# A mixture-of-experts block on one core: where the routing arithmetic of two-tile pairs is done

## The edit

The negative of the top logit is taken by a maximum over the logits that negates its result, instead of by a multiplication by -1 of the top value. The two products that make a row's weight move from VectorE to GpSimd (`weigh_rows`), in front of the pair's first dispatch. The choices of each pair keep a tile of their own, and TensorE sums those of earlier pairs into the ranks; VectorE's running count goes. The first half of pair 1's rows is dispatched ahead of `rsqrt2` of pair 2 and `normalise` of the last tile, the second half ahead of both `rsqrt2` of pair 3. The count for the second stage's tables has its own products behind the last ranks.

```diff
+            nc.gpsimd.memset(pick[:, :, 0, :, :], 0.0)
...
+            def weigh_rows(i):
+                gp.wait_ge(esinv_ready, i + 1)
+                if reuses_rows(i):
+                    gp.wait_ge(rows_out, i * 64)
+                    nc.gpsimd.tensor_tensor(row_dest, row_dest, pair_step[:, :, :], ALU.add)
+                gp.wait_ge(tg_ready, 1)
+                gp.wait_ge(e2_ready, i + 1)
+                steps.link(nc.gpsimd.tensor_tensor(share[:, :, :], e2[:, :, :], tg[:, 1:2].unsqueeze(2).to_broadcast([P, 2, 2]),
+                                                   ALU.mult))
+                nc.gpsimd.tensor_tensor(rows_of(i)[:, :, :, D + 1:D + 2].rearrange("p t k a -> p t (k a)"), share[:, :, :],
+                                        esinv[:, :].unsqueeze(2).to_broadcast([P, 2, 2]), ALU.mult).then_inc(weights_ready, 1)
             def dispatch(i, n):
                 if n == 0:
+                    weigh_rows(i)
                     gp.wait_ge(slots_ready, i + 1)
                     gp.wait_ge(row_copied, i + 1)
-                    if reuses_rows(i):
-                        gp.wait_ge(rows_out, i * 64)
-                        steps.did(nc.gpsimd.tensor_tensor(row_dest, row_dest, pair_step[:, :, :], ALU.add))
+                    gp.wait_ge(weights_ready, i + 1)
...
                 normalise(2 * i, 0)
+            dispatch(PAIR_TURNS - 3, 0)
             rsqrt2(PAIR_TURNS - 2)
             normalise(TILES - 1, 1)
-            dispatch(PAIR_TURNS - 3, 0)
+            dispatch(PAIR_TURNS - 3, 1)
             rsqrt2(PAIR_TURNS - 1, (0,))
-            dispatch(PAIR_TURNS - 3, 1)
             rsqrt2(PAIR_TURNS - 1, (1,))
...
                     last = nc.vector.max(MX[:, n, :], LG[:, n, :])
-                steps.link(last)
-                nc.vector.tensor_scalar(ntop[:, :], MX[:, :, 0], -1.0, None, ALU.mult).then_inc(ntop_ready, 1)
+                steps.did(last)
+                nc.vector.tensor_reduce(ntop[:, :], LG[:, :, :], AX_X, ALU.max, negate=True).then_inc(ntop_ready, 1)
+                steps.wait()
                 for n in range(2):
                     last = nc.vector.max_index(IX[:, n, :], MX[:, n, :], LG[:, n, :])
                 steps.link(last)
-                nc.vector.tensor_tensor(pick[:, :, :, :], iota4, IX[:, :, 0:2].unsqueeze(3).to_broadcast([P, 2, 2, E]),
+                nc.vector.tensor_tensor(pick[:, i, 1:3, :, :], iota4, IX[:, :, 0:2].unsqueeze(3).to_broadcast([P, 2, 2, E]),
                                         ALU.is_equal).then_inc(picks_ready, 1)
...
             def place(i):
                 dve.wait_ge(e2_ready, i + 1)
-                steps.link(nc.vector.reciprocal(esinv[:, :], esum[:, :]))
-                if reuses_rows(i):
-                    dve.wait_ge(rows_out, i * 64)
-                nc.vector.scalar_tensor_tensor(rows_of(i)[:, :, :, D + 1:D + 2].rearrange("p t k a -> p t (k a)"), e2[:, :, :],
-                                               tg[:, 1:2], esinv[:, :].unsqueeze(2).to_broadcast([P, 2, 2]), ALU.mult,
-                                               ALU.mult)
+                if from_(i, 1):
+                    dve.wait_ge(weights_ready, i)
+                nc.vector.reciprocal(esinv[:, :], esum[:, :]).then_inc(esinv_ready, 1)
...
-            def count_choices():
-                    steps.link(nc.vector.tensor_reduce(picked[:, :], pick[:, :, :, :].rearrange("p t k e -> p e t k"),
-                                                       mybir.AxisListType.XY, ALU.add))
-                    nc.vector.tensor_tensor(before[:, :], before[:, :], picked[:, :], ALU.add).then_inc(before_ready, 1)
...
             def ranks(i):
+                pe.wait_ge(ntop_ready, i + 1)
+                both = before[:, :].unsqueeze(1).to_broadcast([P, 2, E])
+                nc.tensor.matmul(rk, ones_b[:, :], both, start=True, stop=False)
+                for j in range(i):
+                    for n in range(2):
+                        for k in range(2):
+                            nc.tensor.matmul(rk, ones_b[:, :], pick[:, j, 1 + n, k, :].unsqueeze(1).to_broadcast([P, 2, E]),
+                                             start=False, stop=False)
+                pe.wait_ge(picks_ready, i + 1)
+                for k in range(2):
+                    nc.tensor.matmul(rk, ones_b[:, :], pick[:, i, 0:2, k, :], start=False, stop=False)
+                for k in range(2):
+                    last = nc.tensor.matmul(rk, lower_b[:, :], pick[:, i, 1:3, k, :], start=False, stop=k == 1)
                 last.then_inc(rank_ready, 1)
```

More of the change, by code:

```diff
@@ L173, in gated_block_kernel @@
         esinv = sb("esinv", [P, 2])
-        pick = sb("pick", [P, 2, 2, E], BF16)
-        picked = sb("picked", [P, E], BF16)
+        share = sb("share", [P, 2, 2])
+        pick = sb("pick", [P, TILES // 2, 3, 2, E], BF16)
         before = sb("before", [P, E], BF16)
         prod = sb("prod", [P, 2, 2, E])
-        slot = sb("slot", [P, 2, 2], U32)
-        last_slot = [sb(f"last_slot{n}", [P, 2, 2], U32) for n in range(2)]
+        slots = [sb(f"slot{n}", [P, 2, 2], U32) for n in range(TILES // 2)]
         T8u = sb("T8u", [1, E], U32)
@@ L222, in gated_block_kernel @@
                              for a, w in ((0, P), (256, E), (320, E)))
-        ct_ps = SC[0][0:1, 384:384 + E]
+        ct_ps = SC[1][0:1, 0:E]
         HP, DP = bank[4:6], bank[7]
@@ L258, in gated_block_kernel @@
         yT_ready, yT_copied, row_copied = sem("yT_ready"), sem("yT_copied"), sem("row_copied")
-        acc_read, before_ready = sem("acc_read"), sem("before_ready")
+        acc_read, weights_ready = sem("acc_read"), sem("weights_ready")
+        esinv_ready = sem("esinv_ready")
         logits_ready, ntop_ready, e2_ready = sem("logits_ready"), sem("ntop_ready"), sem("e2_ready")
@@ L262, in gated_block_kernel @@
         rows_out = sem("rows_out")
+        count_ready = sem("count_ready")
         tables_ready = sem("tables_ready")
@@ L304, in slot_of @@
         def slot_of(i):
-            return last_slot[i % 2] if has_own_rows(i) else slot
+            return slots[i]
         def reuses_rows(i):
@@ L620, in weigh_choices @@
                 if from_(i, 1):
-                    act.wait_ge(slots_ready, i)
+                    act.wait_ge(weights_ready, i)
                 for n in range(2):
@@ L857, in place @@
                 dve.wait_ge(e2_ready, i + 1)
-                steps.link(nc.vector.reciprocal(esinv[:, :], esum[:, :]))
-                if reuses_rows(i):
-                    dve.wait_ge(rows_out, i * 64)
-                nc.vector.scalar_tensor_tensor(rows_of(i)[:, :, :, D + 1:D + 2].rearrange("p t k a -> p t (k a)"), e2[:, :, :],
-                                               tg[:, 1:2], esinv[:, :].unsqueeze(2).to_broadcast([P, 2, 2]), ALU.mult,
-                                               ALU.mult)
+                if from_(i, 1):
+                    dve.wait_ge(weights_ready, i)
+                nc.vector.reciprocal(esinv[:, :], esum[:, :]).then_inc(esinv_ready, 1)
                 dve.wait_ge(rank_ready, i + 1)
-                steps.link(nc.vector.tensor_tensor(prod[:, :, :, :], pick[:, :, :, :],
+                steps.link(nc.vector.tensor_tensor(prod[:, :, :, :], pick[:, i, 1:3, :, :],
                                                    rk_ps[is_last(i)].unsqueeze(2).to_broadcast([P, 2, 2, E]), ALU.mult))
@@ L869, in place @@
                     nc.vector.tensor_reduce(slot_of(i)[:, :, :], prod[:, :, :, :], AX_X, ALU.add).then_inc(slots_ready, 1)
-            def count_choices():
-                with nc.allow_low_precision("counts are whole numbers up to 2 * TILES + CAP / P * E, exact in bf16"):
-                    steps.link(nc.vector.tensor_reduce(picked[:, :], pick[:, :, :, :].rearrange("p t k e -> p e t k"),
-                                                       mybir.AxisListType.XY, ALU.add))
-                    nc.vector.tensor_tensor(before[:, :], before[:, :], picked[:, :], ALU.add).then_inc(before_ready, 1)
             def pair_turn(i, begun=False):
@@ L896, in pair_turn @@
                     place(i - 2)
-                    count_choices()
             maxima(0, 0)
@@ L944, in _ @@
             place(PAIR_TURNS - 1)
+            dve.wait_ge(count_ready, 1)
             with nc.allow_low_precision("counts are whole numbers below 2^24"):
@@ L1172, in ranks @@
             def ranks(i):
[L1174 to L1177, removed]
+                rk = rk_ps[is_last(i)]
+                pe.wait_ge(ntop_ready, i + 1)
+                both = before[:, :].unsqueeze(1).to_broadcast([P, 2, E])
+                nc.tensor.matmul(rk, ones_b[:, :], both, start=True, stop=False)
+                for j in range(i):
                     for n in range(2):
@@ L1180, in ranks @@
                         for k in range(2):
[L1181 to L1189, removed]
@@ new lines, in ranks, with counts @@
+                last.then_inc(rank_ready, 1)
+            def counts():
```

(8 more changed lines are left out.)

## The program it belongs to

```python
logits = x @ gate_w + gate_b                       # 1024 tokens x 8 experts
probs = softmax(logits)
top_w, top_idx = top_k(probs, 2)
top_w = top_w / sum(top_w)                         # two weights per token
h = silu(einsum('td,edf->tef', x, w1)) * einsum('td,edf->tef', x, w3)
out = einsum('ted,te->td', einsum('tef,efd->ted', h, w2), combine)   # combine holds top_w
x = x + tanh(g_ffn) * out
```

## Where the time went without the edit

| | |
|---|---|
| time, median of 3 runs | 200.55 us (200.29 to 203.91) |
| span of the profiled execution | 201.2 us |
| busy TensorE matmul | 165.0 us (82%) |
| busy VectorE (DVE) | 103.8 us (52%) |
| busy ScalarE (ACT) | 106.6 us (53%) |
| busy GpSimd (POOL) | 86.9 us (43%) |
| loop of pair turns to the last dispatched row | about 54 to 113 us of the span |
| the 23 expert steps and the output | about 113 to 201 us |

### One profiled run, no edit

How to read it: one execution, slowest core, us unless ns; L and a number is a source line. 1 busy time by engine, 2 the same in 40 slices (tenths; PEclk the granted TensorE clock), 3 DMA queues, 4 the chain that set the end, 5 groups by cost and what they waited for, 6 DMA issues and landing times.

```text
span 201.2 us, 3816 instructions
## 1 busy us (share of the span) xinstructions
PE 165.0 (82%) x1092; PEld 144.3 (72%) x1093; DVE 103.8 (52%) x306; ACT 106.6 (53%) x292; POOL 86.9 (43%) x91
## 2 busy tenths in 40 slices
PE   6569699899999996977953689999999999999300
PEld 6449497699998985866933558998888788988200
DVE  1575916769757999999555021332232322332013
ACT  2256836975077886693541025666556466666200
POOL 4313892947404535865877101233133232333302
PEclk9958999999999999999995858999999999999955
DMA  5699999999980000100111120111111111110045
GB/s 164 171 345 391 339 177 188 187 180 122 196 254 5 0 0 0 30 30 2 43 40 53 49 57 0 43 46 40 39 53 42 31 40 35 48 35 0 3 153 159
DMA packets 23831, 19.04 MB, mean 95 GB/s; under 512 B 3158, under 2 KB 19955, under 8 KB 23814
## 3 DMA queue, kind: packets, MB, share of 16 engines
q1 hardware_dynamic: 22112, 16.63, 37.1%
q0 software_dynamic: 1248, 2.12, 3.4%
q10 hardware_dynamic: 453, 0.08, 0.2%
HBM read 11.45 MB, written 7.82 MB: 96 GB/s over the span
## 4 chain that ended last, share of the span: by engine, by line
PE 60%; DVE 17%; DMA 8%; issue 5%; POOL 4%; ACT 3%; DVEq 1%; ACTq 1%; SPq 0%; POOLq 0%
PE bank L1285 11%; PE bank L1002 10%; PE bank L1005 9%; PE bank L1003 8%; PE bank L1273 6%; PE bank L1222 4%; PE bank L1074 4%; PE bank L1148 3%; DMA gates<-in_g_ffn_dram 3%; POOL dispatched L466 3%; DVE nM L792 3%; DMA PR<-returned 2%; DVE PR L802 2%; DVE RS L808 2%; PE bank L1134 2%
## 5 line engine op out<-in xcount | busy, mean ns | idle before, releaser
L502 POOL DMA_INDIRECT returned<-WS x23 | 22.5, 978 | 56.7 <-ACT WS L682 56.7
L980 DVE TENSOR_TENSOR HC<-SG,bank 128x256 f32<-128x256 f32 x46 | 17.3, 417 | 48.5 <-ACT SG L666 42.5
L1285 PE MATMUL bank<-W,HC 128*128 x184 | 24.6, 276 | 0.8 <-ACT HC L672 0.8
L447 POOL TENSOR_TENSOR PR<-PR,RI 128x1232 f32<-128x1232 f32 (+1 forms) x8 | 17.5, 2188 | 17.7 <-DVE RI L810 17.6
L1285 PEld LDWEIGHTS bank<-W,HC 128*128 128x128 f32 x184 | 22.4, 191 | 3.5 <-issue 1.7
L1002 PE MATMUL bank<-W_hi,XT_hi 128*128 x46 | 21.4, 465 | 0.8 <-DVE XT_lo L969 0.8
L1148 PE MATMUL bank<-VO,early 128*128 128x128 f32 (+1 forms) x160 | 20.2, 276 | 0.0
L1148 PEld LDWEIGHTS bank<-VO,early 128*128 128x128 f32 (+1 forms) x160 | 18.9, 192 | 0.0
L1005 PE MATMUL bank<-W_lo,XT_hi 128*128 x46 | 18.8, 409 | 0.0
L1003 PE MATMUL bank<-W_hi,XT_lo 128*128 x46 | 18.7, 407 | 0.0
L597 ACT ACTIVATE early<-bank 128x384 f32<-128x384 f32 (+2 forms) x24 | 11.3, 490 | 13.6 <-PE bank L1134 13.0
(11 more groups left out here) (161 smaller groups left out, 361.5 us busy)
## 6 DMA issues: line engine op xcount, KB each, us to landing
dispatched<-padrow SPq DMA_DIRECT2D x1, 2340.0 KB, 33.6
dispatched<-padrow SPq DMA_DIRECT2D x1, 2275.0 KB, 19.0
W<-in_L_ffn_w_dram SPq DMA_DIRECT2D x2, 1024.0 KB, 10.1
WS<-dispatched SPq DMA_DIRECT2D x23, 65.0 KB, 1.8
WS<-in_L_ffn_w_dram SPq DMA_DIRECT2D x2, 512.0 KB, 6.4
VO<-in_L_ffn_w_dram SPq DMA_DIRECT2D x2, 512.0 KB, 11.0
PR<-returned SPq DMA_DIRECT2D x4, 256.0 KB, 3.5
X<-in_x_dram SPq DMA_DIRECT2D x2, 256.0 KB, 5.2
```

Source lines behind the costliest of these rows:

```text
L447: nc.gpsimd.tensor_tensor(v, v, RI[:, u, h0:H].unsqueeze(2).to_broadcast([P, H - h0, J]), ALU.mult).then_inc(probs_ready, 1)
L502: gp.indirect_dma_start(returned[:, :], bass.IndirectOffsetOnAxis(RT[:, k, D:D + 1].bitcast(U32), 0), YO[:, k, :], None, bounds_check=RETU ...
L980: nc.vector.tensor_tensor(HH[:, u, cs], SG[:, u, cs], UP[u][:, cs], ALU.mult).then_inc(he_ready, 1)
L1285: last = nc.tensor.matmul(DP[:, 0:D], HT[:, u, c, :], W2[:, bass.ds(e, 1), c * P:(c + 1) * P].rearrange("p a f -> p (a f)"), start=c == 0, ...
```

## A guess before measuring

Bound: VectorE's waits from about 63 to 92 us, GpSimd's dispatches from 102 us to the last row. Last tile 1.5 us earlier, less 1.1 us for weights: about 0.5 us, 200.0 us; predicted 199.9 us, between 198.3 and 201.4.

## Timing with the edit

Slower: a run takes 1.8% more time than it did.

The changed kernel took 203.98 us (median of 6 runs, 203.64 to 205.15) against 200.66 us before (6 runs, 199.75 to 203.91): ratio 1.0175, 95% interval 1.0132 to 1.0219. Beside more runs, 12 of the changed kernel (median 203.86 us) and 17 of the kernel before (202.66 us), the ratio was 1.008, interval 1.0044 to 1.0117. The change makes the kernel slower, by less than 2%; forecast were 199.9 us. The ratios leave out runs that lie more than 1.5% above the fastest of their kernel; the medians of all runs give 1.0165 and 1.0059.

A forecast was written before the change was run, and what follows sets the result against it.

The forecast's parts named there:

- VectorE is relieved in the loop: In the loop's turns, moving weights and counting off VectorE saves some 1.7 us a turn, 3.2 us by end of turn 3.
- the hold of the sign change: In the loop, GpSimd's normalisation stretched this VectorE operation to 1.51 us; `pick` would be held instead, freeing only 0.3 us.
- Little of it reaches the last tile: Behind the loop's gain, GpSimd gives much back; the last tile's attention comes only 1.5 us earlier.
- The shorter last `normalise`: On GpSimd, the last normalisation no longer collides with VectorE's share and falls from 1.73 to about 0.9 us.
- The price of the weights: In GpSimd's queue, each `weigh_rows` costs about 0.55 us with gaps; the two behind the last tile take back 1.1 us.
- The sum: Over the whole kernel, the gain at the last tile less the weights in the queue: about 0.5 us earlier, 200.0 us.
- The 88 us behind them are untouched: After GpSimd's dispatches of the last rows, the remaining 88 us of the kernel stay as they were.
- The way to the other side: GpSimd already the bound, loop gain eaten, queued weights costing 1.2 us or more: 201.7 us; no chance of its own given.
- the delayed `rsqrt2`: On GpSimd, pair 2's `rsqrt2` waits behind pair 1's first dispatch, about 2.5 us; in the slower case it eats the loop's gain.

## Review

### Why the forecast of 199.9 us was wrong

The measured outcome was 203.98 us against 200.66, later 203.86 against 202.66. Its main cause is the weight products in GpSimd's queue behind the loop. There GpSimd's dispatches are the bound, and two sets of weights made the way from the last tile's `rsqrt2` to the last dispatch 11.97 us long instead of 9.79. With the weights of the last two pairs put back on VectorE, and all else of the change kept, the kernel took 201.87 us, 2.1 us less, and the last dispatch came 1.9 us earlier. With nothing but the weights moved, in the kernel before, the last dispatch came 3.3 us later and the kernel took 205.27 us. Times of dispatches and variances are counted from the start of the second `normalise` in each trace (52.58 us before, 53.71 us after), as nothing changed holds that one up.

- **VectorE is relieved in the loop: right.** The forecast said that the weights and the count leave VectorE, that `pick` takes over the hold of the sign change, and that 3.2 us are won by the end of turn 3. `pick` was held for 2.30 us in turn 3, and the variance of pair 2 was started after 36.71 us instead of 39.38, 2.7 us earlier. The working has a slip: 1.4 us of weights and 0.5 us of counting are not 1.7 us a turn; the two counting operations took 0.20 and 0.16 us, with which 1.7 us is right.
- **Little of it reaches the last tile: right in kind, but the delay was put too small.** The forecast let pair 1's dispatch ahead of `rsqrt2` of pair 2 cost 2.5 us and put the last tile 1.5 us earlier. That `rsqrt2` started 3.3 us after its variance was there, and the last tile's came only 0.83 us earlier. The shorter last `normalise` was forecast well (0.9 us; measured 0.96). With pair 1's dispatches back behind that `normalise`, the last tile's `rsqrt2` came another 0.6 us earlier, and the kernel took 203.63 us: the order of GpSimd's work was not what mattered, its amount was.
- **The price of the weights: the step that failed.** The forecast priced a set of weights at 0.55 us, as two additions of 0.20 us and their gaps, and so 1.1 us for the two behind the loop. They cost 2.18 us. The products took 0.2 us each as forecast; unpriced was that the DMA behind them started 0.87 us after the second one. The set of pair 0, inside the loop, cost as much: from `rsqrt2` of that pair to the next `normalise` it took 4.69 us instead of 3.49. With the waits that stood between product and DMA moved ahead of the products the gap was 0.29 us, but that kernel took 203.83 us, as its last tile came later, at a lower clock in its trace.
- **The sum.** Forecast was an end 0.5 us earlier (1.5 less 1.1 us is 0.4, and 199.9 us lies 0.1 us below the stated sum). The last dispatch came 1.35 us later, a miss of about 1.8 us: 1.1 us is the price of the weights, 0.7 us the last tile.
- **"The 88 us behind them are untouched": not contradicted by the traces, though the clock there was left out.** From the first load of rows to the read of what came back it took 78.40 and 77.76 us in two traces of the changed kernel, and 78.98, 77.85 and 78.10 us in three of the kernel before. TensorE's empty products ahead of the expert steps began 1.1 us earlier and the rows landed later, which left TensorE idle for 3.45 and 3.98 us in front of those steps instead of 1.46 to 1.82 us; but the granted clock fell to half in the first steps of all five. With 26 empty products in place of 12, which cut the idling to 0.87 us, the changed kernel took 202.14 us in another comparison, 1.8 us less, of which its trace shows 0.4 to 1.1 us in the expert steps.
- **The way to the other side was named, and undersized.** It had GpSimd as the bound and weights of 1.2 us or more, for 201.7 us. The bound and the weights were the mechanism, at 2.18 us; the delayed `rsqrt2` left 0.8 us of the gain of the loop, where it was to eat all of it, and the clock was not in it.

What stays open: of the 3.3 us of the first comparison the queue explains 1.35. The rest is about what the kernel before gains in its shorter runs: the median of its 34 longer ones is 202.98 us, 0.9 to 1.0 us below the changed kernel. The 1.2 us between the medians of the later runs are close to the 1.35 us too, though the one median is of two groups. With the weights back on VectorE the kernel was still slower than the kernel before in the same comparison (201.87 against 200.82 us, ratio 1.0045, interval 1.0007 to 1.0083), with its last dispatch 0.5 us earlier. Why 22 of 56 runs of the kernel before were 2 us shorter than the rest, and none of 18 of the changed one, no trace shows, for no short run was profiled; the mean granted clocks of the runs overlap, 0.934 to 0.944 in the short ones and 0.922 to 0.937 in the others.

### What to carry to other kernels

Before work moves to an engine because that engine is idle on average, look at the stretch that the end of the kernel waits for: GpSimd was 43% busy, and yet in the last 12 us before the rows were out it was the bound: two sets of two products of 0.2 us cost 2.2 us there, while the 2.7 us won on VectorE earlier had shrunk to 0.8 us on the way. Price a small operation in an issuing engine's queue by the distance from the instruction before it to the one behind it, waits included, and not by its busy time. And compare the span of a profiled execution with the times beside it: 201.2 us of span stood beside a time of 200.55 us, though in the other runs a time lies 1.7 to 1.9 us above its span (205.15 and 203.3 us in one of them), so the profile was not of the run that gave the median.

### What the runs showed of the hardware

- A GpSimd product of 128 x 4 takes 0.20 us, but the indirect DMA behind it began 0.86 to 1.01 us after it where the waits for slots, copied rows, weights, an earlier step and blank regions stood between, and 0.28 to 0.30 us where only that for the weights did. Behind an `rsqrt2` of 0.58 us, with four of these waits between, it began after 0.20 us. An indirect DMA of 128 rows came every 1.26 us.
- Which VectorE instruction is held until GpSimd's normalisation ends is settled by what else is in the stretch: with the 1.51 us sign change gone, `pick`, 0.19 us before, took 2.30 us to the end of the normalisation of the same turn.
- In the traces with 1.5 to 4.0 us of TensorE idling before the expert steps, the granted clock stood at half for part of the first 8 us of them; with more empty products in front of the rows it stood at full throughout those steps' first 8 us in the kernel before (no idling), and at a mean of 0.79 in the changed one (0.87 us of idling).
